# A convolution block on one core: where the depthwise tile and the residual are added in the dense stage, and what Pool does at two other places

## The chip, the cores and the metric

The kernel runs on one core of a Trainium2 chip. The metric is the device time of one launch in microseconds (us). Engines are named as the profile names them: PE is TensorE (PEld its weight loads), DVE is VectorE, ACT is ScalarE, POOL is GpSimd, and SP issues the DMAs.

## The reference

The input x has 16 images of 256 channels and 56 x 56 pixels. Each channel group of 8 is normalised over its image, then

```python
rep = silu(bn(conv3x3(xn)) + bn(conv1x1(xn)))
y = rep + depthwise7x7(xn, dw7) + depthwise7x7(xn, dwk)
out = x + silu(bn(y))
```

conv3x3 and conv1x1 are dense (256 to 256 channels) and are merged into one 3x3 kernel; the two depthwise kernels are merged too. Everything is in float32; products on PE are split into 16-bit high and low parts, three products for one.

## The kernel before

**Two stages, one after the other.** The first, `depthwise`, goes over 32 chunks of 8 channels with all 16 images: group statistics (DVE, with small products on PE for chunks 0 to 2, and with POOL from chunk 3 on: `ON_ARRAY = 3`), normalisation into strips (POOL), transposes on PE, high parts (ACT) and low parts (DVE), a banded product on PE, and its result goes to DRAM. The second, `dense`, goes over 16 images, 2 half images (`h`), 2 halves of the output channels (`c`): 64 tiles. It computes the 3x3 convolution by a transform over rows: six products of 18 matmuls each, 108 matmuls a tile.

**The dense stage's order is written out by hand**, in `image()` of each engine (PE L1349, ACT L1472, DVE L1656, SP L1325); the engines meet by semaphores alone, and each goes through its own list in order. In a tile `t` = (b, h, c):

- DVE: `transform(..., 0)` (L1572 to L1578) makes the first four of six planes of the next half image's input for channel half `c`; `add_depthwise` (L1644) adds the depthwise result of the tile before, t-1, to its activated rows; `pair(0)` (L1613, L1614) combines the first products of this tile; `transform(..., 1)` (L1581 to L1584); `take_low` for the first planes (L1591, 128x1680); `pair(2)` (L1618, L1619); `rows` (L1626, L1627); `add_residual` of tile t-1 (L1651); `take_low` for the last planes (L1591, 128x840); `finish_rows` (L1637).
- ACT: `activate_first` of t-1 (L1447, two instructions), `take_product(0)` (L1438), `take_high` (L1407), `activate_last` of t-1 (L1459), `take_product(2)` (L1438), `take_high` (L1407), and `normalise` (L1428, three instructions), which normalises the half image after the next for channels `c`.
- SP, for a half image: `load_x` (L1304, L1305: the half image that `normalise` reads, and its statistics), then for each tile `load_tile` (L1312, L1317: depthwise result and residual input) and `store` of the tile before (L1323), which waits for its residual.
- PE: products in the order 1, 2, 3, 4, 0, 5. The first product of a half image needs the low parts of both channel halves, the second of which is the last `take_low` of the tile before.

The last four tiles (image 15) normalise nothing more, and its second half prepares no input. Between the stages ("the passage") DVE and ACT prepare the first half image (L1543 to L1550), ACT normalises the second (L1428), and PE already works on tile 0.

Of the kernel before, what the change touches and what calls it, by code (L numbers as in the profile page):

```python
# [9 lines left out]
ALU = mybir.AluOpType  # L10
# [19 lines left out]
STRIPS = 4  # L30
# [25 lines left out]
EARLY = 3  # L56


ON_ARRAY = 3
LANES = 32  # L60
assert LANES % CC == 0

# [44 lines left out]
def build(nc, x, w3, g1, b1, m1, v1, w1, g2, b2, m2, v2, dw7, dwk, g3, b3, m3, v3, ident_d, perm_d, gmat_d, x_chunks,  # L107
# [17 lines left out]
    with root:  # L125
# [40 lines left out]
        @block.gpsimd  # L166
        def _(pool):
            first.pool(pool)

        @block.sync  # L170
        def _(sp):
# [75 lines left out]
def depthwise(nc, ctx, sb, sem, bank, pair, mem, weights, consts, dw7, dwk, xc, x3, vec_d, sc_d, dw_d, st_d):  # L247
# [105 lines left out]
    def is_step(n, k):  # L353
        return isinstance(n, int) and n == k
# [25 lines left out]
    def gpsimd(pool):  # L380
# [61 lines left out]
        nc.gpsimd.memset(ones16, 1.0).then_inc(w_ones, 1)  # L442
        for n in range(2):
            normalise(n, n, n)

        def step(n, m, s, r, q):
            if has(n, CHUNKS - 3):
# [151 lines left out]
    def tensor(pe):  # L599
# [101 lines left out]
        def step(n, m, s, r, q):  # L701
            for c in range(CC):
                convolve(n, s, c)

                if has(n, CHUNKS - 2) and c < BLOCKS:
                    for i in range(CELLS):
                        turn(n + 1, 1 - s, c, i)
                if is_step(n, 0):
                    if c == 1:
                        group_mean(2)  # L710
                    if c == 2:
                        group_var(2)
                if is_step(n, 3) and c == 1:
                    pe.wait_ge(q_var, ON_ARRAY)
                    pe.wait_ge(bn_loaded, 16 * 12)
                    pe.wait_ge(ident_loaded, 16)
                    nc.tensor.transpose(GS[:, ROWS:ROWS + 3 * 4 * CT], bn_rows[:], ident[0:3 * 4 * CT, 0:3 * 4 * CT]
                                        ).then_inc(bn_turned, 1)
                if n in SUM_STEPS and c == 1:
                    weight_sum(n, SUM_STEPS.index(n))  # L720
                if n in (15, 16) and c == 1:
                    weight_rows(n, n - 15)
# [9 lines left out]
    def scalar(act, prepare_high):  # L732
# [82 lines left out]
        def step(n, m, s, r, q):  # L815
            for c in range(CC):
                if has(n, CHUNKS - 2) and c < BLOCKS:
                    take_high(n + 1, 1 - s, c)
                take_conv(n, m, s, c)
                if is_step(n, 0) and c == 3:  # L820
                    group_std(2)
                if is_step(n, 4) and c == 0:
                    act.wait_ge(w_step, 2)
# [27 lines left out]
    def vector(dve):  # L851
# [14 lines left out]
        def stat_aggregate(s):  # L866
            nc.vector.bn_aggr(mv[:], bn[s][:].rearrange("p k v -> p (k v)")).then_inc(q_aggr, 1)
# [232 lines left out]
        def step(n, m, s, r, q):  # L1100

            for c in range(CC):
                if is_step(n, 0):
                    if c == 0:
                        stat_pieces_done(2)
                        stat_aggregate(0)
                    if c == 2:
                        stat_deviation(2, 1, 0)
                    if c == 3:
                        stat_variance(2)  # L1110
                        stat_scale(2, 0)
                    if c < EARLY:
                        stat_piece(0, 3, c)
# [75 lines left out]
def dense(nc, ctx, sb, sem, bank, banks, mem, x3, dw_d, st_d, out3):  # L1189
# [201 lines left out]
    def first_high(act, c, part):  # L1391
# [5 lines left out]
        nc.scalar.copy(U[0][:, 0, c, ks].rearrange("p k y x -> p (k y x)"),  # L1397
                       Uf[c][:, ks].rearrange("p k r -> p (k r)")).then_inc(done[c], 1)

    def high_part(act):  # L1400
        def take_high(k, h, c, half):


            act.wait_ge(u_ready[c], k * HALVES + half + 1)
            wait(act, full[ORDER[-1]], k * CT - CT)
            ks = MADE[half]
            nc.scalar.copy(U[h][:, 0, c, ks].rearrange("p k y x -> p (k y x)"),  # L1407
                           Uf[c][:, ks].rearrange("p k r -> p (k r)")).then_inc(u_high[c], 1)

        return take_high  # L1410
# [6 lines left out]
    def scalar(act):  # L1417
# [44 lines left out]
        for part in (1, 2):  # L1462
            for c in range(CT):
                first_high(act, c, part)
        for c in range(CT):
            normalise(0, 1, c)
        def image(b, more):
            for h in range(2):
                for c in range(CT):
                    before = previous(b, h, c)  # L1470
                    if before:
                        activate_first(*before)  # L1472
                    take_product(b, h, c, 0)
                    if more or h == 0:
                        take_high(b * 2 + h + 1, 1 - h, c, 0)
                    if before:
                        activate_last(*before)
                    take_product(b, h, c, 2)
                    if more or h == 0:
                        take_high(b * 2 + h + 1, 1 - h, c, 1)  # L1480
                    if more:
                        normalise(b + 1, h, c)
        images(act, image)
# [112 lines left out]
    def vector(dve):  # L1596
# [62 lines left out]
        def image(b, more):  # L1659
            for h in range(2):  # L1660
                for c in range(CT):
                    prepare = more or h == 0
                    k = b * 2 + h + 1
                    if prepare:
                        transform(k, 1 - h, c, 0)
                    if before := previous(b, h, c):
                        add_depthwise(*before)
                    pair(b, h, c, 0)
                    if prepare:
                        transform(k, 1 - h, c, 1)  # L1670
                        take_low(k, 1 - h, c, 0)
                    end = not prepare and c == 1
                    if before and end:
                        add_residual(*before)
                    pair(b, h, c, 2)
                    rows(b, h, c)
                    if before and not end:
                        add_residual(*before)
                    if prepare:
                        take_low(k, 1 - h, c, 1)  # L1680
                    if more or h == 0 or c == 0:
                        finish_rows(b, h, c)
        images(dve, image)
# [29 lines left out]
        last_residual(0)  # L1713
        last_residual(1)
        last_residual(2)
    stage.sync, stage.tensor, stage.scalar, stage.vector, stage.prepare_high = sync, tensor, scalar, vector, prepare_high
    return stage


# [33 lines left out]
```

## Time and profile before

| | us |
|---|---|
| median of 3 runs | 1653.86 (1646.86 to 1657.84) |
| the profiled execution's own time | 1650.67 |
| its span, first to last instruction | 1648.9 |
| the first stage, to about | 484 |
| PE busy in 40 slices | 9 in nearly all |

The busy lines say how full an engine is, not who waits for whom. A timeline row gives start and duration in us, the engine, the line of the kernel, the operation, out<-in with partitions x elements, the count of merged instructions, and in brackets the idle time of the engine just before and what ended it. A duration can overlap the next instruction's start by a tenth of a microsecond.

### The profile page before, as it was taken

Reading aid. Unit: us, or ns where it says so; the run is one execution under the profiler, and the core shown is the slowest. Engines: PE = TensorE matmul, PEld = TensorE weight load, DVE = VectorE, ACT = ScalarE, POOL = GpSimd, SP = SyncE. Lnnn points to the kernel's source line nnn. Section 1 sums busy time; section 2 is a strip of 40 time slices with the busy share of each in tenths; the row PEclk is TensorE's granted clock in tenths of the full one; section 3 lists DMA queues with packets and bytes.
Section 4 is the critical chain, followed back from the end, with each engine's and each line's share of the span. In section 5 each row is a group of like instructions: output and inputs, shape, how many; then the busy total and the mean of one; then the engine's idle time right before and its main releaser. Section 6 shows DMA issues by size and latency. Waiting matters only on the chain.

```text
span 1648.9 us, 31400 instructions
## 1 busy us (share of the span) xinstructions
PE 1605.5 (97%) x13117; PEld 1116.7 (68%) x13117; DVE 1503.7 (91%) x1945; ACT 958.0 (58%) x1149; POOL 257.3 (16%) x451
## 2 busy tenths in 40 slices
PE   4999999999998999999999999999999999999997
PEld 4999999999974555555555555555555555555554
DVE  7798888999899999999999999999999999999985
ACT  3677777777766555555554554555555455455533
POOL 2555555566630000000000000000000000000000
PEclk9999999999999999999999999999999999999999
DMA  8999999999874545445544544554554455454443
GB/s 262 255 333 327 297 311 270 314 291 294 228 247 169 190 158 199 176 158 180 211 183 171 203 159 158 199 210 164 184 190 158 172 204 197 158 202 173 158 146 128
DMA packets 130886, 345.79 MB, mean 210 GB/s; under 512 B 22816, under 2 KB 89656, under 8 KB 130744
## 3 DMA queue, kind: packets, MB, share of 16 engines
q1 hardware_dynamic: 130744, 343.78, 62.1%
q8 instruction: 103, 1.69, 0.4%
q14 instruction: 39, 0.32, 0.1%
HBM read 239.97 MB, written 103.78 MB: 208 GB/s over the span
## 4 chain that ended last, share of the span: by engine, by line
PE 91%; DVE 5%; issue 2%; ACT 1%; POOL 1%; DVEq 0%; POOLq 0%; ACTq 0%
PE banks L1383 67%; PE banks L649 14%; PE banks L627 9%; DVE high L924 2%; ACT high L743 0%; POOL mid L431 0%; DVE bn L860 0%; DVE high L1591 0%; DVE high L1065 0%; DVE high L1550 0%; DVE high L1627 0%; ACT mid L1428 0%; ACT high L1447 0%; ACT high L1492 0%; DVE high L1543 0%
## 5 line engine op out<-in xcount | busy, mean ns | idle before, releaser
L1383 PE MATMUL banks<-high,low 128*128 128x392 f16 x6912 | 1150.0, 328 | 8.0 <-DVE high L1591 6.2
L1383 PEld LDWEIGHTS banks<-high,low 128*128 128x128 f16 x6912 | 669.4, 97 | 488.3 <-DVE high L1591 6.5
L1447 ACT ACTIVATE high<-high,bias,scale 128x784 f32<-128x784 f32 x126 | 134.7, 1117 | 384.2 <-DVE high L1637 384.2
L649 PE MATMUL banks<-high 120*128 120x168 f16 (+3 forms) x4608 | 301.2, 219 | 3.6 <-DVE high L924 1.4
L649 PEld LDWEIGHTS banks<-high 120*128 120x128 f16 (+1 forms) x4608 | 294.0, 97 | 8.8 <-DVE high L924 1.6
L924 DVE TENSOR_TENSOR high<-banks,high 120x1024 f16<-120x1024 f32 x192 | 232.6, 1212 | 37.2 <-ACT high L743 36.7
L743 ACT CAST high<-banks 120x1024 f16<-120x1024 f32 x192 | 193.8, 1010 | 79.4 <-PE banks L627 79.3
L627 PE MATMUL banks<-turn,mid 128*120 128x128 f32 (+1 forms) x1536 | 208.6, 280 | 8.4 <-DVE high L924 5.2
L1407 ACT CAST high<-high 128x1680 f16<-128x1680 f32 x124 | 154.0, 1242 | 96.3 <-DVE high L1578 81.5
L1591 DVE TENSOR_TENSOR high<-high 128x1680 f16<-128x1680 f32 x124 | 181.4, 1463 | 0.0
L627 PEld LDWEIGHTS banks<-turn,mid 128*120 128x120 f32 (+1 forms) x1536 | 165.3, 136 | 10.3 <-DVE high L924 6.8
L431 POOL TENSOR_SCALAR mid<-low,neg,st 128x952 f32<-128x952 f32 (+1 forms) x126 | 158.7, 1275 | 0.0
L752 ACT ACTIVATE high<-banks,sc 128x392 f32<-128x392 f32 x256 | 147.8, 590 | 4.9 <-PE banks L649 2.9
L860 DVE BATCH_NORM_STATS2 bn<-low 128x6 f32<-128x448 f32 x224 | 131.7, 613 | 2.5 <-DMA low<-in_x_chunks 2.5
L1644 DVE TENSOR_TENSOR high<-high 128x1568 f32<-128x1568 f32 x63 | 112.3, 1782 | 4.3 <-ACT high L1447 4.3
L1459 ACT ACTIVATE high<-high,bias,fold 128x1568 f32<-128x1568 f32 x63 | 106.8, 1695 | 9.7 <-DVE high L1644 3.0
L1651 DVE TENSOR_TENSOR high<-high 128x1568 f32<-128x1568 f32 x63 | 112.4, 1783 | 0.0
L1637 DVE TENSOR_TENSOR high<-high,banks 128x784 f32<-128x784 f32 x63 | 61.1, 971 | 26.8 <-PE banks L1383 26.8
L1428 ACT ACTIVATE mid<-mid,stp 128x812 f32<-128x812 f32 (+1 forms) x96 | 80.1, 909 | 0.0
L1428 ACT ACTIVATE mid<-low,stp 128x812 f32<-128x812 f32 (+1 forms) x90 | 75.1, 907 | 0.0
L1572 DVE SCALAR_TENSOR_TENSOR mid<-mid 128x840 f32<-128x840 f32 x62 | 63.6, 1026 | 1.4 <-ACT mid L1428 1.4
L1626 DVE TENSOR_TENSOR high<-mid 128x784 f32<-128x784 f32 x64 | 62.4, 975 | 2.2
(138 smaller groups left out, 872.9 us busy)
## 6 DMA issues: line engine op xcount, KB each, us to landing
low<-in_x_chunks SPq DMA_DIRECT2D x64, 784.0 KB, 14.4
depthwise_out<-high SPq DMA_DIRECT2D x32, 1568.0 KB, 13.2
high<-depthwise_out SPq DMA_DIRECT2D x64, 784.0 KB, 7.4
high<-in_x SPq DMA_DIRECT2D x64, 784.0 KB, 8.7
out<-high SPq DMA_DIRECT2D x63, 784.0 KB, 3.8
high<-band_vectors SPq DMA_DIRECT2D x64, 450.0 KB, 8.4
low<-in_x SPq DMA_DIRECT2D x16, 1624.0 KB, 7.8
mid<-in_x SPq DMA_DIRECT2D x16, 1624.0 KB, 7.8
```

What stands on the lines that cost most here:

```text
L431: nc.gpsimd.tensor_scalar(dst, src, neg[s][:], st[s][:, 1:2], ALU.add, ALU.mult).then_inc(xp_ready, STRIPS // len(POOL_STRIPS) if n == 0 e ...
L627: last = nc.tensor.transpose(T[v % 2][0:size, i * P:(i + 1) * P], Xp[s][:, at:at + size], perm[:])
L649: last = nc.tensor.matmul(dst, D[s][0:size, zd, c, v, :], band[:, r0:r0 + y1 - y0, 0:SW], start=(v == 0 and j == 0), stop=(v == BLOCKS - 1 ...
L743: nc.scalar.copy(dst, src).then_inc(t_high, 1)
L752: nc.scalar.activation(Oc[s][:, c, :], A[c % ACC][:, 0:CELL][:, ::-1], ACT.Copy, scale=sc[:, n * CC + c:n * CC + c + 1]).then_inc(cv_free, 1)
L860: nc.vector.bn_stats(bn[q % 2][:, k, :], Xa[q][:, k * size:(k + 1) * size]).then_inc(q_pieces, 1)
L924: nc.vector.tensor_tensor(low, src, high, ALU.subtract).then_inc(t_low, 1)
L1383: last = nc.tensor.matmul(acc, wt[k][:, zw, ci, dx, c * P:(c + 1) * P], U[h][:, zx, ci, PLACE[k], :, 2 * dx:2 * dx + W], start=(n == 0), s ...
L1407: nc.scalar.copy(U[h][:, 0, c, ks].rearrange("p k y x -> p (k y x)"), Uf[c][:, ks].rearrange("p k r -> p (k r)")).then_inc(u_high[c], 1)
L1428: done = nc.scalar.activation(dst, src, ACT.Identity, bias=stp[h][:, c, 0:1], scale=stp[h][:, c, 1:2])
L1447: done = nc.scalar.activation(dst, src, ACT.Silu, bias=bias1[:, c:c + 1], scale=scale1[:, c:c + 1])
L1591: nc.vector.tensor_tensor(low, Uf[c][:, ks].rearrange("p k r -> p (k r)"), high, ALU.subtract).then_inc(u_low[c], 1)
```

## The change

Four things, all in the order of the lists:

1. In the dense stage, in tiles that prepare a next half image, DVE adds the depthwise tile of t-1 behind the last `take_low`, ahead of `finish_rows`, and the residual of t-2 (not t-1) behind the first `take_low`. ACT has `activate_last` of t-1 behind the second `take_high`, ahead of `normalise`. SP's list is the same.
2. At the passage, POOL normalises channel half 0 of the second half image; ACT has half 1 alone.
3. The statistics of chunk 2 go by POOL, as those of chunks 3 and later (`ON_ARRAY = 2`).
4. ACT takes the square root for chunk 2 one convolution earlier.

```diff
-ON_ARRAY = 3
+ON_ARRAY = 2
@@ first stage, POOL: after normalise(0), normalise(1)
+        group_parts(2)
+        group_variance(2, 0)
@@ first stage, PE
-                if is_step(n, 0):
-                    if c == 1:
-                        group_mean(2)
-                    if c == 2:
-                        group_var(2)
@@ first stage, ACT
-                if is_step(n, 0) and c == 3:
+                if is_step(n, 0) and c == 2:
                     group_std(2)
@@ first stage, DVE, step 0
+                    if c == 1:
+                        turn_stats(2)
                     if c == 2:
-                        stat_deviation(2, 1, 0)
+                        group_sums(2)
                     if c == 3:
-                        stat_variance(2)
+                        dve.wait_ge(st_stored[0], 16)
+                        dve.wait_ge(xp_ready, STRIPS)
                         stat_scale(2, 0)
@@ dense stage, new
+    def gpsimd(pool):
+        pool.wait_ge(mem.first_loaded[1], 32)
+        pool.wait_ge(u_ready[0], HALVES)
+        for i, (dst, src) in enumerate(normalised(xn[0], X[1], 0)):
+            done = nc.gpsimd.tensor_scalar(dst, src, stp[1][:, 0, 1:2], stp[1][:, 0, 0:1], ALU.mult, ALU.add)
+            if i == 2:
+                done.then_inc(xn_ready[0], 1)
@@ dense stage, ACT
-        for c in range(CT):
-            normalise(0, 1, c)
+        act.wait_ge(mem.first_loaded[1], 32)
+        normalise(0, 1, 1)
                     if more or h == 0:
                         take_high(b * 2 + h + 1, 1 - h, c, 0)
-                    if before:
+                    prepare = more or h == 0
+                    if before and not prepare:
                         activate_last(*before)
                     take_product(b, h, c, 2)
-                    if more or h == 0:
+                    if prepare:
                         take_high(b * 2 + h + 1, 1 - h, c, 1)
+                    if before and prepare:
+                        activate_last(*before)
                     if more:
                         normalise(b + 1, h, c)
@@ dense stage, DVE
                     if prepare:
                         transform(k, 1 - h, c, 0)
-                    if before := previous(b, h, c):
+                    before = previous(b, h, c)
+                    earlier = before and previous(before[2], before[1], before[3])
+                    waiting = earlier and (prepare or c == 0)
+                    if waiting and not prepare:
+                        add_residual(*earlier)
+                    if before and not prepare:
                         add_depthwise(*before)
                     pair(b, h, c, 0)
                     if prepare:
                         transform(k, 1 - h, c, 1)
                         take_low(k, 1 - h, c, 0)
+                    if waiting and prepare:
+                        add_residual(*earlier)
...
                     pair(b, h, c, 2)
                     rows(b, h, c)
-                    if before and not end:
+                    if prepare:
+                        take_low(k, 1 - h, c, 1)
+                    if before and prepare:
+                        add_depthwise(*before)
+                    if before and not prepare and not end:
                         add_residual(*before)
-                    if prepare:
-                        take_low(k, 1 - h, c, 1)
```

ACT in the dense stage before, from the first product's copy of a tile to that of the next (L1438 copies a product, L1407 makes high parts, L1459 is `activate_last`, L1428 `normalise`, L1447 `activate_first`):

```order
L1438 ACTIVATE mid<-banks1 128x392 [waits y_ready1,product_full1]
L1407 CAST high<-high 128x1680 [waits product_full5,u_ready1]
L1459 ACTIVATE high<-high,bias3,fold3 128x1568 [waits z_ready0]
L1438 ACTIVATE turn<-banks2 128x392 [waits y_ready1,product_full3]
L1407 CAST high<-high 128x840 [waits product_full5,u_ready1]
L1428 ACTIVATE mid<-mid,stp1 128x7x4x29 [waits u_ready1]
L1428 ACTIVATE mid<-mid,stp1 128x7x4x29
L1428 ACTIVATE mid<-mid,stp1 128x2x29
L1447 ACTIVATE high<-high,bias1,scale1 128x28x28 [waits out_stored1,y_ready1]
L1447 ACTIVATE high<-high,bias1,scale1 128x28x28
L1438 ACTIVATE mid<-banks0 128x392 [waits y_ready0,product_full1]
```

The same stretch in the changed kernel (L1450, L1419, L1471, L1440 and L1459 are the lines that L1438, L1407, L1459, L1428 and L1447 were):

```order
L1450 ACTIVATE mid<-banks1 128x392 [waits y_ready1,product_full1]
L1419 CAST high<-high 128x1680 [waits product_full5,u_ready1]
L1450 ACTIVATE turn<-banks2 128x392 [waits y_ready1,product_full3]
L1419 CAST high<-high 128x840 [waits product_full5,u_ready1]
L1471 ACTIVATE high<-high,bias3,fold3 128x1568 [waits z_ready0]
L1440 ACTIVATE mid<-mid,stp1 128x7x4x29 [waits u_ready1]
L1440 ACTIVATE mid<-mid,stp1 128x7x4x29
L1440 ACTIVATE mid<-mid,stp1 128x2x29
L1459 ACTIVATE high<-high,bias1,scale1 128x28x28 [waits out_stored1,y_ready1]
L1459 ACTIVATE high<-high,bias1,scale1 128x28x28
L1450 ACTIVATE mid<-banks0 128x392 [waits y_ready0,product_full1]
```

`activate_last`, which waits for `z_ready` (the depthwise tile added), now stands directly ahead of `normalise`, `activate_first` and the next tile's first product.

DVE in the dense stage before, from `pair(0)` of a tile to the next `transform`:

```order
L1613 TENSOR_TENSOR mid<-mid,banks0 128x392 [waits product_full2,product_free1,y_ready1]
L1614 TENSOR_TENSOR mid<-mid,banks0 128x392
L1581 TENSOR_TENSOR mid<-mid 128x840 [waits u_ready0]
...
L1591 TENSOR_TENSOR high<-high 128x1680 [waits u_high0]
L1618 SCALAR_TENSOR_TENSOR mid<-mid,banks1 128x392 [waits product_full4,product_free3]
L1619 SCALAR_TENSOR_TENSOR mid<-banks1,mid 128x392
L1626 TENSOR_TENSOR high<-mid 128x784 [waits rep_ready0,product_free4]
L1627 SCALAR_TENSOR_TENSOR high<-mid 128x784
L1651 TENSOR_TENSOR high<-high 128x1568 [waits xr_loaded1,f_ready1]
L1591 TENSOR_TENSOR high<-high 128x840 [waits u_high0]
L1637 TENSOR_TENSOR high<-high,banks2 128x2x392 [waits product_full5,product_full0,y_part0]
```

The same stretch in the changed kernel (L1667 is `add_residual`, L1660 `add_depthwise`, L1607 `take_low`):

```order
L1629 TENSOR_TENSOR mid<-mid,banks0 128x392 [waits product_full2,product_free1,y_ready1]
L1630 TENSOR_TENSOR mid<-mid,banks0 128x392
L1597 TENSOR_TENSOR mid<-mid 128x840 [waits u_ready0]
...
L1607 TENSOR_TENSOR high<-high 128x1680 [waits u_high0]
L1667 TENSOR_TENSOR high<-high 128x1568 [waits xr_loaded0,f_ready0]
L1634 SCALAR_TENSOR_TENSOR mid<-mid,banks1 128x392 [waits product_full4,product_free3]
L1635 SCALAR_TENSOR_TENSOR mid<-banks1,mid 128x392
L1642 TENSOR_TENSOR high<-mid 128x784 [waits rep_ready0,product_free4]
L1643 SCALAR_TENSOR_TENSOR high<-mid 128x784
L1607 TENSOR_TENSOR high<-high 128x840 [waits u_high0]
L1660 TENSOR_TENSOR high<-high 128x1568 [waits dwt_loaded1,rep_ready1]
L1653 TENSOR_TENSOR high<-high,banks2 128x2x392 [waits product_full5,product_full0,y_part0]
```

The residual waits for another tile (`f_ready0`, that of t-2), and the depthwise tile stands at the end. `pair(0)` waits for `product_free1`, which ACT's first product copy gives.

## Rows read from the trace of the kernel before

**Rows 1.** Busy time in the dense stage, 560 to 1563.2 us, of each engine.

```profile
560.00:1563.20 1003.20, 1003.20 (x6050) 585.14 (x6048) 944.41 (x1065) 538.02 (x561) 0.00 (x0) 1.00 0.50 182
```

**Rows 2.** Timeline of DVE, one dense tile and the next one's start (columns: above).

```profile
799.45 1.02 DVE L1572 SCALAR_TENSOR_TENSOR mid<-mid 128x840 f32<-128x840 f32 x1
...
803.29 1.78 DVE L1644 TENSOR_TENSOR high<-high 128x1568 f32<-128x1568 f32 x1
...
805.00 0.55 DVE L1613 TENSOR_TENSOR mid<-mid,banks 128x392 f32<-128x392 f32 x1
...
805.94 1.02 DVE L1581 TENSOR_TENSOR mid<-mid 128x840 f32<-128x840 f32 x1
...
808.02 1.90 DVE L1591 TENSOR_TENSOR high<-high 128x1680 f16<-128x1680 f32 x1
...
810.48 0.56 DVE L1618 SCALAR_TENSOR_TENSOR mid<-turn,banks 128x392 f32<-128x392 f32 x1 [0.56 <-PE banks L1383]
...
813.33 1.78 DVE L1651 TENSOR_TENSOR high<-high 128x1568 f32<-128x1568 f32 x1
815.03 1.02 DVE L1591 TENSOR_TENSOR high<-high 128x840 f16<-128x840 f32 x1
...
816.48 0.97 DVE L1637 TENSOR_TENSOR high<-high,banks 128x784 f32<-128x784 f32 x1 [0.43 <-PE banks L1383]
...
817.37 1.02 DVE L1572 SCALAR_TENSOR_TENSOR mid<-mid 128x840 f32<-128x840 f32 x1
```

**Rows 3.** Timeline of ACT in the same tile.

```profile
799.57 2.14 ACT L1447 ACTIVATE high<-high,bias,scale 128x784 f32<-128x784 f32 x2 [6.05 <-DVE high L1637]
...
801.62 0.47 ACT L1438 ACTIVATE mid<-banks 128x392 f32<-128x392 f32 x1
...
805.11 1.70 ACT L1459 ACTIVATE high<-high,bias,fold 128x1568 f32<-128x1568 f32 x1
...
808.93 2.50 ACT L1428 ACTIVATE mid<-low,stp 128x812 f32<-128x812 f32 x3
```

**Rows 4.** Timeline of SP behind that tile's residual, and the next normalisation on ACT.

```profile
815.14 0.34 SPq L1323 DMA_DIRECT2D out<-high  x1
815.58 0.38 SPq L1304 DMA_DIRECT2D mid<-in_x  x1
816.00 0.96 SPq L1305 DMA_DIRECT2D stp<-gn_stats  x1
...
826.85 2.51 ACT L1428 ACTIVATE mid<-mid,stp 128x812 f32<-128x812 f32 x3
```

**Rows 5.** Landing of line 1304's 30 loads, and of line 1305's.

```profile
DMA to landing us min/median/max: 6.4/7.8/8.0
```

```profile
DMA to landing us min/median/max: 6.4/7.8/9.3
```

**Rows 6.** Timeline of the passage: DVE, ACT and PE.

```profile
496.40 4.88 ACT L1428 ACTIVATE mid<-mid,stp 128x812 f32<-128x812 f32 x6
...
498.91 1.03 DVE L1572 SCALAR_TENSOR_TENSOR mid<-mid 128x840 f32<-128x840 f32 x1 [1.35 <-ACT mid L1428]
...
512.27 1.02 DVE L1572 SCALAR_TENSOR_TENSOR mid<-mid 128x840 f32<-128x840 f32 x1
...
527.21 1.02 DVE L1591 TENSOR_TENSOR high<-high 128x840 f16<-128x840 f32 x1
...
528.29 17.00 PE L1383 MATMUL banks<-high,low 128*128 128x392 f16 x85 [6.16 <-DVE high L1591]
```

**Rows 7.** Timeline of POOL: two normalisations of a first half image.

```profile
465.45 7.23 POOL L479 TENSOR_SCALAR mid<-low,stp 128x812 f32<-128x812 f32 x6 [0.57 <-DMA stp<-gn_stats]
```

**Rows 8.** Two-microsecond stretches; after PE, PEld, DVE, ACT, POOL: PEclk, DMA share, GB/s.

```profile
38.00:40.00 2.00, 1.01 (x8) 1.01 (x9) 1.97 (x7) 0.53 (x2) 0.00 (x0) 0.73 0.96 273
...
528.00:530.00 2.00, 1.71 (x6) 0.84 (x7) 2.00 (x4) 0.85 (x1) 0.00 (x0) 0.50 1.02 326
```

**Rows 9.** Timeline of the start, chunk 2's statistics: PE and DVE.

```profile
38.99 0.58 PE L609 MATMUL banks<-dev,turn 128*128 128x1 f32 x2 [2.00 <-DVE dev L878]
...
44.56 0.17 DVE L910 RECIPROCAL newton<-std 128x1 f32<-128x1 f32 x1 [3.38 <-ACT std L758]
```

More of the change, by code:

```diff
@@ L168, in _ @@
             first.pool(pool)
+            second.pool(pool)
         @block.sync
@@ L1676, in image @@
                     rows(b, h, c)
-                    if before and not end:
-                        add_residual(*before)
                     if prepare:
                         take_low(k, 1 - h, c, 1)
+                    if before and prepare:
+                        add_depthwise(*before)
+                    if before and not prepare and not end:
+                        add_residual(*before)
                     if more or h == 0 or c == 0:
@@ L1715, in vector @@
         last_residual(2)
-    stage.sync, stage.tensor, stage.scalar, stage.vector, stage.prepare_high = sync, tensor, scalar, vector, prepare_high
+    stage.pool, stage.sync, stage.tensor, stage.scalar = gpsimd, sync, tensor, scalar
+    stage.vector, stage.prepare_high = vector, prepare_high
     return stage
```

## The prediction

> **What bounds the kernel now.** I read the busy lines by stretch first: from 560 to 1563 us PE is busy for all of 1003.20 us at full clock, in 6050 matmuls of 166 ns, while DVE works 944 us, 94% [rows 1]. So the dense stage runs at PE's pace, and no faster order on DVE or ACT can shorten it; it can only be made longer. Then the timeline of one tile: DVE comes to the same place every 17.92 us (799.45, 817.37) and waits 0.56 and 0.43 us in it, both times for PE [rows 2]. Its slack is 1.0 us a tile. ACT looks half idle, but 6.05 us of its idle time stand in one piece, in front of `activate_first`, waiting for DVE's `finish_rows` [rows 3]. A gap in one piece is room only for what needs nothing that comes later. Last the passage and the start, where PE does wait: 6.16 us for the last low parts of tile 1 [rows 6], at a granted clock of 0.50, the 1.2 GHz level, behind it [rows 8], and 2.00 us for chunk 2's deviation [rows 9].
>
> **Start, chunk 2's statistics (a gain of 4 us, bounds 0 and 6).** PE no longer waits 2.00 us, loses its 0.58 us instruction, and the clock, at 0.73 in the stretch behind that wait, need not fall [rows 8, 9]; DVE's 3.38 us wait for the square root shrinks as ACT takes it one convolution earlier. All of it would be some 6 us; nothing, if DVE's new wait for POOL's sums replaces the old one. I take 4, nearer the upper end, since PE is busy from there on and carries it along. That `group_std` blocks ACT until POOL is done is the risk in it.
>
> **Passage (a gain of 4.5 us at PE's second half image).** POOL takes a normalisation: 7.23 us for two, so 3.6 us for one [rows 7], at the same time as ACT does its half, 4.88 / 2 = 2.4 us [rows 6]. DVE's 1.35 us wait goes: tile 0 begins at 497.56, not 498.91. It takes 13.36 us as before (498.91 to 512.27), so tile 1 begins at 510.92. Bounds: DVE slowed or POOL late, 0; all of it, 1.35. In tile 1 the low parts come without depthwise tile (1.70) and residual (1.70) ahead of them: 3.84 + 0.94 + 2.08 + 1.82 + 2.85 + 1.02 = 12.55 us by the tile rows [rows 2], and stand at 523.5 where the old ones ended at 528.2 [rows 6]. PE's gap falls from 6.16 to 1.4 us, and the half clock behind it goes too, which cost 17.00 - 85 x 0.166 = 2.9 us [rows 6]. If PE still set the pace, this would be worth 4.8 + 2.9 = 7.7 us. What takes the pace away from it comes now.
>
> **Dense stage, the new loop.** In the new order DVE's `add_depthwise` ends late in a tile. ACT stands waiting for it in front of `activate_last`, and behind that in its list stand `normalise`, `activate_first` and the first product of the next tile; DVE's `pair(0)` of the next tile waits for that copy, and everything up to the next `add_depthwise` stands behind `pair(0)`. That closes a ring. I add it up from starts to starts (an instruction starts about 0.09 us before its predecessor ends). ACT: `activate_last` 1.61, `normalise` 2.41, `activate_first` 2.05, product 0.47, and 0.07 for two handovers, 6.61 us [rows 3]. DVE: `pair(0)` 0.94, `transform` 2.08, low parts 1.82, residual 1.70, `pair(2)` and `rows` 2.85, low parts 0.94, depthwise 1.78, 12.11 us [rows 2]. The ring is 18.72 us, PE's tile 17.92. Meanwhile DVE has only `finish_rows` and `transform`, 0.89 + 3.84 = 4.73 us, to fill ACT's 6.61: the work on DVE is the same as before, its order is what costs 1.9 us of waiting in a tile.
>
> **Dense stage, the load.** SP's list is unchanged, and `load_x` stands behind the store of the tile whose residual comes later now. Before, the store is issued at 815.14, the x load 0.44 and its statistics 0.86 later, and `normalise` reads them at 826.85 [rows 4], while they land 7.8 us after their issue, at 823.8 [rows 5]: 3 us to spare. Now that residual ends 0.94 + 2.08 + 1.82 + 1.78 = 6.62 us behind `pair(0)` of the very tile in which `normalise` wants the data; they are there 0.03 + 0.86 + 7.8 = 8.69 us later, ACT would be free after 5.49 + 0.04 + 1.61 = 7.14. It waits 1.55 us, in every second tile. That way round is 6.62 + 8.69 + 2.41 + 2.05 + 0.47 + 0.04 = 20.28 us. The unknown is the landing: 6.4 to 9.3 us in the rows [rows 5]; I take 7.8, the median, because the same transfers stand around it in the queue as before.
>
> The Trainium skill, "DMA: Bandwidth & Descriptors", section "Anatomy of one DMA", gives for one DMA 2.0 us plus bytes / 436 GB/s (fitted for the path through GpSimd), which for this load of 1.66 MB is an estimate of 5.8 us. By it the wait would be gone and the sum that of the first rival below, 1689; the trace has 7.8 us for the same load, and this decides.
>
> **The sum.** A half image takes 20.28 + 18.72 = 39.00 us instead of 35.84: 3.16 more. PE begins half image 1 at 523.5; `pair(0)` of tile 2 comes at 510.92 + 3.84 + 10.41 + 6.61 = 531.78 (10.41 is the DVE part without a residual), that of tile 3 at 552.06, the low parts for half image 2 at 562.5. Before, by 528.29 + 2.9 + 35.84, they were needed at 567.0. So 4.5 us are gained there, 8.5 with the start. From then on 28 half images (2 to 29, those behind which ACT still normalises) lose 3.16 each: 88.5 us. In image 15 there is no normalisation in the ring (16.3 us), PE leads again, and the end is as it was; the last tiles have one residual (1.70 us) more on a DVE that has no input to prepare there. Removed DVE waits, SP's other loads (needed a tile later) and the stores (two half tiles before `activate_first` needs the buffer) cost nothing. Net 88.5 - 8.5 = 80 us: 1650.67 + 80 = 1730.7 for the profiled execution; the median of the runs lies 3.2 above it, which gives **1734 us**, 4.8% slower.
>
> **Rivals.**
>
> *The load is in time* (17%). If it lands within 6.2 us, only the ring is left: 2 x 18.72 = 37.44, 1.60 more per half image, 28 x 1.60 = 44.8, less the 8.5 and the 1.55 that tile 3 then comes earlier, 35 us: 1689. For it: the 6.4 us at the low end of the rows [rows 5]. Against it: 7.8 is the median and 8.0 the highest of thirty x loads. The page named above would have it so, by its estimate.
>
> *Load and clock are worse* (14%). The store, the x load and the next tile's loads go out close together, and if x or its statistics land at 9.3 us [rows 5], each of 29 half images loses 1.5 more: 1777. PE now has a gap of 3.2 us per half image; the clock fell behind a wait of 2.00 us at the start [rows 8, 9]. PE at half clock for some microseconds eats its own gap, and would delay `pair(0)` by some 0.7 us: 28 x 0.7 = 20, 1753.
>
> *PE keeps the pace* (7%), the other side. ACT's part of the ring has to come down from 6.61 to 5.8 us, at which the ring is PE's 17.92. The place is the gap of 6.05 us [rows 3]: were `normalise` in it free of the late wait (its input there, ACT ahead of DVE by 2.4 us), the ring would be 16.3. Then start and passage are pure gain: 4 + 7.7, 1642, 0.7% faster. Against it: the order rows show `normalise` directly behind the wait for `z_ready`, and ACT goes through its list in order.
>
> *The forecast* has the remaining 62%.
>
> **How the numbers follow.** The forecast's own spread is 15 us each way (0.3 us of landing, 0.2 us in the ring, 4 at the start). The range of 1686 to 1766 holds it, most of the first rival, and the second up to the clock case and part of the load's; it leaves out about 18%. A difference of 1% (16.5 us) is about what a measurement of this kernel can tell from no change. Slower by over 1% is the forecast and the first two rivals, 0.90 (I keep some back for an error in the ring); the third lies mostly within 1%, 0.06, and with a full gain at the start above it, 0.04.
>
> **What would show it.** In the changed profile: DVE waits for ACT's product copy before `pair(0)`, 1.9 us in one tile and 3.4 in the next; ACT waits about 1.5 us for the x load or its statistics in every second tile, and for `add_depthwise` in each; PE waits some 3.2 us per half image for the last low parts; DVE's busy share falls to about 87%. A tile pair of 35.8 us would prove the ring wrong; one of 37.4 the load. A PE gap at the passage above 3 us would make the passage's part wrong, and PE reaching the dense stage no earlier than before the start's.

## The result

The changed kernel takes 1752.47 us (median of 4 runs, 1750.74 to 1758.46) where the kernel before takes 1652.11 (4 runs). The ratio is 1.0613, with a 95% interval of 1.0586 to 1.064: 6.1% slower. The forecast was 1734 (1686 to 1766), slower. The profiled execution took 1752.73, 22 us more than the 1730.7 of the sum. The median is 18.5 us above the forecast: more than the 15 us that the forecast gave itself, and inside its range. A single execution below, 1767.73 us in experiment 4, ran at a lower clock than the others (0.947) and counts in no ratio.

The page of the changed kernel: engines, then the chain that ended last.

```profile
span 1750.9 us, 31401 instructions
PE 1635.1 (93%) x13113; PEld 1122.1 (64%) x13113; DVE 1499.6 (86%) x1943; ACT 936.9 (54%) x1146; POOL 264.6 (15%) x463
...
PE 32%; DVE 28%; DMA 17%; issue 13%; ACT 7%; SPq 2%; POOL 0%; DVEq 0%; POOLq 0%; ACTq 0%
```

PE still looks like the bound by its share, but it is on the chain for a third of the time only. The rest goes round through DVE, ACT and the DMA of the next half image. Only POOL has more work than before (264.6 us against 257.3); all have gaps.

Busy time from 543.8 to 1602.0 us, the stretch in which the ring turns (the stretch's length, then PE, PEld, DVE, ACT, POOL, PEclk, DMA share, GB/s):

```profile
543.80:1602.00 1058.20, 990.47 (x5795) 566.56 (x5794) 901.52 (x1023) 500.83 (x539) 0.00 (x0) 0.97 0.46 166
```

PE was busy for the whole stretch before [rows 1]; here it stands idle for 68 us and at a mean clock of 0.97, and DVE is down from 94% to 85%.

The timeline of one turn and the next (excerpt: rows of ACT, DVE, PE's weight loads and SP):

```profile
902.78 1.70 ACT L1471 ACTIVATE high<-high,bias,fold 128x1568 f32<-128x1568 f32 x1 [8.12 <-DVE high L1660]
...
906.04 2.51 ACT L1440 ACTIVATE mid<-low,stp 128x812 f32<-128x812 f32 x3 [1.56 <-DMA stp<-gn_stats]
...
908.45 2.08 ACT L1459 ACTIVATE high<-high,bias,scale 128x784 f32<-128x784 f32 x2
910.43 0.47 ACT L1450 ACTIVATE mid<-banks 128x392 f32<-128x392 f32 x1
...
910.99 0.56 DVE L1629 TENSOR_TENSOR mid<-mid,banks 128x392 f32<-128x392 f32 x1 [3.52 <-ACT mid L1450]
...
915.84 1.79 DVE L1667 TENSOR_TENSOR high<-high 128x1568 f32<-128x1568 f32 x1
...
921.33 1.78 DVE L1660 TENSOR_TENSOR high<-high 128x1568 f32<-128x1568 f32 x1
921.47 23.50 PEld L1385 LDWEIGHTS banks<-high,low 128*128 128x128 f16 x143 [1.94 <-DVE high L1607]
...
923.15 1.70 ACT L1471 ACTIVATE high<-high,bias,fold 128x1568 f32<-128x1568 f32 x1 [8.12 <-DVE high L1660]
...
924.75 2.50 ACT L1440 ACTIVATE mid<-low,stp 128x812 f32<-128x812 f32 x3
...
927.15 2.09 ACT L1459 ACTIVATE high<-high,bias,scale 128x784 f32<-128x784 f32 x2
...
929.13 0.49 ACT L1450 ACTIVATE mid<-banks 128x392 f32<-128x392 f32 x1
...
929.71 0.56 DVE L1629 TENSOR_TENSOR mid<-mid,banks 128x392 f32<-128x392 f32 x1 [1.86 <-issue]
...
934.56 1.79 DVE L1667 TENSOR_TENSOR high<-high 128x1568 f32<-128x1568 f32 x1
...
936.37 0.34 SPq L1325 DMA_DIRECT2D out<-high  x1
...
936.83 0.38 SPq L1306 DMA_DIRECT2D mid<-in_x  x1
...
937.57 0.67 SPq L1307 DMA_DIRECT2D stp<-gn_stats  x1
...
945.62 2.49 ACT L1440 ACTIVATE mid<-mid,stp 128x812 f32<-128x812 f32 x3 [2.05 <-DMA stp<-gn_stats]
```

Read it as a ring. `add_depthwise` (L1660) releases `activate_last` (L1471); behind it ACT goes through `normalise` (L1440), `activate_first` (L1459) and the product copy (L1450), and only then can `pair(0)` (L1629) start, which leads to the next L1660. From 910.99 to 929.71 are **18.72 us**, as worked out from [rows 2, 3]. PE's tile is 17.92. In the turn with a load in it ACT stands 1.56 us in front of L1440. Where [rows 3] had one gap of 6.05 us in front of `activate_first`, there is one of 8.12 in front of `activate_last`, and nothing but work from there to the product copy. At the bottom is why the load is late: the residual (L1667) ends at 936.35, the store (L1325) waits for it, and the x load and its statistics (L1306, L1307) are issued only behind the store; `normalise` waits 2.05 us for them.

The waits of the whole execution (who waited for whom; total, times, longest):

```profile
DVE mid L1629 <- issue: 96.3, 32, 5.0
...
PE banks L1385 <- DVE high L1607: 75.3, 30, 4.6
...
DVE mid L1629 <- ACT mid L1450: 70.2, 27, 4.2
...
ACT mid L1440 <- DMA stp<-gn_stats: 53.1, 29, 3.1
```

I read the first and the third as the same wait, for ACT's product copy: under both names it lasts about 1.9 us in one tile and 3.5 us or more in the next. Why the profile gives two names is not shown.

The two places outside the ring: the passage (POOL, DVE, PE), and in the first stage PE's wait for a load of band vectors and ACT's waits for stores.

```profile
496.69 5.73 POOL L1408 TENSOR_SCALAR mid<-mid,stp 128x812 f32<-128x812 f32 x3 [20.59 <-DVE high L1559]
```

```profile
497.62 1.80 DVE L1559 SCALAR_TENSOR_TENSOR high<-mid 128x840 f32<-128x840 f32 x1
...
502.45 1.03 DVE L1588 SCALAR_TENSOR_TENSOR mid<-mid 128x840 f32<-128x840 f32 x1 [0.30 <-POOL mid L1408]
...
536.70 0.56 DVE L1629 TENSOR_TENSOR mid<-mid,banks 128x392 f32<-128x392 f32 x1 [1.89 <-issue]
...
557.03 0.56 DVE L1629 TENSOR_TENSOR mid<-mid,banks 128x392 f32<-128x392 f32 x1 [3.49 <-issue]
```

```profile
40.75 0.15 DVE L908 RECIPROCAL newton<-std 128x1 f32<-128x1 f32 x1
```

```profile
48.64 1.57 PE L652 MATMUL banks<-high 120*128 120x84 f16 x18 [2.77 <-DMA high<-band_vectors]
```

```profile
ACT high L750 <- DMA depthwise_out<-high: 6.7, 4, 2.8
```

Chunk 2's scale comes at 40.75 instead of 44.56 [rows 9], 3.8 us earlier, as forecast. Then PE runs into a load that has not landed, and later ACT into stores; the first stage ends 3 us later than before. At the passage POOL needs 5.73 us, not half of 7.23 [rows 7], and while it works DVE's L1559 takes 1.80 us where its fellow a moment earlier took 1.03; DVE's wait is 0.30 instead of 1.35 [rows 6], but the whole is no earlier: from PE's first dense product to `pair(0)` of tile 0 are 19.19 us, where they were 18.73.

### The profile page after: what moved, and what is told of

Read it like the earlier page. It is cut to its first block, busy times and chain, and to the rows that moved or that the text cites. A ratio compares the mean times of both kernels' runs of the same rounds, so it can differ in the third digit from the quotient of the medians.

```text
span 1750.9 us, 31401 instructions
## 1 busy us (share of the span) xinstructions
PE 1635.1 (93%) x13113; PEld 1122.1 (64%) x13113; DVE 1499.6 (86%) x1943; ACT 936.9 (54%) x1146; POOL 264.6 (15%) x463
## 4 chain that ended last, share of the span: by engine, by line
PE 32%; DVE 28%; DMA 17%; issue 13%; ACT 7%; SPq 2%; POOL 0%; DVEq 0%; POOLq 0%; ACTq 0%
DMA stp<-gn_stats 13%; PE banks L1385 12%; PE banks L652 12%; PE banks L630 8%; DVE high L1607 6%; DVE high L1667 6%; ACT mid L1440 3%; DVE mid L1597 3%; ACT high L1459 2%; DMA depthwise_out<-high 2%; DVE high L1643 2%; DVE high L1660 2%; DVE high L1600 2%; DVE mid L1629 1%; DVE mid L1630 1%
## 5 line engine op out<-in xcount | busy, mean ns | idle before, releaser
L1385 PE MATMUL banks<-high,low 128*128 128x392 f16 x6912 | 1179.0, 333 | 78.0 <-DVE high L1607 75.3
L1471 ACT ACTIVATE high<-high,bias,fold 128x1568 f32<-128x1568 f32 x63 | 106.8, 1696 | 496.6 <-DVE high L1660 496.6
L1419 ACT CAST high<-high 128x1680 f16<-128x1680 f32 x124 | 153.7, 1239 | 87.3 <-DVE high L1600 82.1
L1607 DVE TENSOR_TENSOR high<-high 128x1680 f16<-128x1680 f32 x124 | 181.6, 1465 | 0.0
L1629 DVE TENSOR_TENSOR mid<-mid,banks 128x392 f32<-128x392 f32 x64 | 36.0, 563 | 167.5 <-issue 96.3
L1459 ACT ACTIVATE high<-high,bias,scale 128x784 f32<-128x784 f32 x126 | 132.0, 1097 | 11.4 <-DVE high L1653 11.4
L1660 DVE TENSOR_TENSOR high<-high 128x1568 f32<-128x1568 f32 x63 | 112.5, 1786 | 2.4 <-ACT high L1459 2.4
L1667 DVE TENSOR_TENSOR high<-high 128x1568 f32<-128x1568 f32 x63 | 112.5, 1786 | 0.9 <-ACT high L1471 0.9
L1440 ACT ACTIVATE mid<-mid,stp 128x812 f32<-128x812 f32 (+1 forms) x93 | 77.6, 911 | 29.3 <-DMA stp<-gn_stats 29.3
L1440 ACT ACTIVATE mid<-low,stp 128x812 f32<-128x812 f32 (+1 forms) x90 | 75.2, 910 | 23.9 <-DMA stp<-gn_stats 23.9
```

The costliest lines, as they stand in the source:

```text
L1385: last = nc.tensor.matmul(acc, wt[k][:, zw, ci, dx, c * P:(c + 1) * P], U[h][:, zx, ci, PLACE[k], :, 2 * dx:2 * dx + W], start=(n == 0), s ...
L1440: done = nc.scalar.activation(dst, src, ACT.Identity, bias=stp[h][:, c, 0:1], scale=stp[h][:, c, 1:2])
L1459: done = nc.scalar.activation(dst, src, ACT.Silu, bias=bias1[:, c:c + 1], scale=scale1[:, c:c + 1])
L1607: nc.vector.tensor_tensor(low, Uf[c][:, ks].rearrange("p k r -> p (k r)"), high, ALU.subtract).then_inc(u_low[c], 1)
L1667: nc.vector.tensor_tensor(rep[c][:], rep[c][:], xr[c][:], ALU.add).then_inc(sum_ready[c], 1)
```

## The experiments

All ratios are to the kernel before, run on the same chip alongside.

**1. The new order in the dense stage alone** (`d_order`): the changed kernel with the other three edits undone (excerpt).

```diff
-ON_ARRAY = 2
+ON_ARRAY = 3
...
-            second.pool(pool)
...
-        act.wait_ge(mem.first_loaded[1], 32)
-        normalise(0, 1, 1)
+        for c in range(CT):
+            normalise(0, 1, c)
```

> The kernel before with the new order of DVE and ACT in the dense stage alone; start and passage as before. If the ring of 18.72 us and the late x load carry the loss, a half image takes 39.4 us as in the changed kernel and the whole comes to 1745 to 1752 us: the changed kernel's 1752 less up to 5 us, by which its first stage ended later and POOL's normalisation came late. If a good part of the loss lies in the first stage or in POOL at the passage (the rival), it comes to 1735 or less.

Measured: 1749.37 us, ratio 1.0593 (1.0554 to 1.0633). The whole loss is in this edit, within the 0.4% of the interval; from tile 0's `pair(0)` to the end this kernel takes 1244.1 us and the changed one 1244.6. The rival falls.

**2. Chunk 2's statistics by POOL, and the square root one convolution earlier, alone** (`d_start`), in the kernel before.

> The kernel before with chunk 2's statistics by POOL (and the square root a convolution earlier) alone. My prediction had 4 us of gain. The changed kernel's trace shows chunk 2 ready 3.8 us earlier, but PE then waiting 2.8 us for a load of band vectors, and later ACT waiting 6.7 us in all for stores of depthwise results. If DMA sets the pace of the first stage, this kernel is within 3 us of the kernel before, on either side; if the gain is real and something else ate it in the changed kernel, it is 3 to 4 us faster.

Measured: 1647.69 us over 12 runs, ratio 0.9973 (0.9957 to 0.999): by the ratio 4.5 us faster, by the medians 2.8, and the interval goes from 1.7 to 7.1. There is a gain, and 4 us is within what it can be. The trace of this run shows no waits of ACT for stores in the first stage. Such waits differ from trace to trace: none before, 6.7 us in the changed kernel's profile, 12.6 in the next experiment's, whose first stage is the old one. PE's wait for band vectors is another matter: it stands in seven of the eight kernels with the new start (0.8 to 3.1 us, not in this one), and in none with the old, where in experiment 3 the weight loads alone wait for 0.3 us.

**3. POOL at the passage alone** (`d_pool`).

> The kernel before with POOL normalising one channel half at the passage, alone. By the changed kernel's trace POOL takes 5.7 us for it, not the 3.6 that I took, and DVE's 1.35 us wait is not removed but is about as long or is spent in slower DVE instructions. So 0 to 1 us slower than before. By my prediction, 1.35 us faster, and PE's gap shorter by as much.

Measured: 1651.19 us, ratio 1.0000 (0.9981 to 1.0019). Nothing, to 3 us. In its trace, as in the changed kernel's, the instruction of DVE that overlaps POOL's work takes 1.80 us (L1554 at 502.01); in experiment 1, where POOL is idle there, it takes 1.03 (L1547 at 492.96). One line of its waits, in a first stage without any edit:

```profile
ACT high L753 <- DMA depthwise_out<-high: 12.6, 6, 3.4
```

**4. The new order in tile 1 alone** (`b_pass`, and again as `b_pass2`), in the kernel before: low parts ahead of the depthwise tile, `activate_last` behind `normalise`, tile 0's residual in tile 2.

```diff
-                    if before := previous(b, h, c):
+                    before = previous(b, h, c)
+                    second = b * 4 + h * 2 + c == 1
+                    if before and not second:
                         add_depthwise(*before)
...
                         take_low(k, 1 - h, c, 0)
+                    if b * 4 + h * 2 + c == 2:
+                        add_residual(0, 0, 0, 0)
...
-                    if before and not end:
+                    if before and not end and not second:
                         add_residual(*before)
                     if prepare:
                         take_low(k, 1 - h, c, 1)
+                    if second:
+                        add_depthwise(*before)
```

> The kernel before, with the new order in tile 1 alone: its low parts ahead of the depthwise tile and the residual of tile 0, which is added in tile 2. If the passage is worth what the prediction said without POOL's part, PE's gap falls from 6.2 to 2.8 us, the clock does not fall, and the kernel is 4 to 6 us faster (3.4 of gap and up to 2.9 of clock). If the clock falls behind a gap of 2.8 us too, 3 us; if the gap before was only PE's own slack, nothing.

Measured: 1652.74 us, ratio 1.0003 (0.9985 to 1.002). The trace read below is that of the second run.

> Again the kernel before with the new order in tile 1 alone. Its first run gave no difference in time, though the kernel with the new order, early x load and early normalisation went from tile 0's first pair to the end in 1140.0 us, against 1146.1 before. What I expect now of the stretch from tile 0's pair to the end: 1140 to 1142. The whole time: 4 to 6 us faster if the first stage ends as early as before; if it does not, the trace shows ACT waiting for stores of depthwise results in the first stage, by as much.

Measured: 1650.75 us, ratio 0.9997 (0.9986 to 1.0007), and 1146.0 us from tile 0's pair to the end, as before the change (1146.1). Both expectations missed. The trace of the second run, PE and then ACT:

```profile
522.35 36.00 PE L1383 MATMUL banks<-high,low 128*128 128x392 f16 x216 [2.77 <-DVE high L1594]
```

```profile
545.73 2.50 ACT L1428 ACTIVATE mid<-mid,stp 128x812 f32<-128x812 f32 x3 [11.36 <-DMA stp<-gn_stats]
```

PE's gap at the passage is 2.77 instead of 6.16 us and its clock stays at 1.00, as forecast. But the residual of tile 0, now in tile 2, holds back a store on SP, and with it an x load: ACT waits 11.36 us for it, and PE has a new gap of 4.1 us a half image later. By the trace the late load gives the whole gain back, with a PE clock of 0.52 in the two microseconds behind the new gap; the same edit with an early load was not run. Such a wait stands once here, and 29 times in the changed kernel.

**5. The changed kernel with the x load a tile earlier** (`a_load`): SP issues it behind the loads of a half image's second tile, ahead of the store that waits.

```diff
-                if more:
-                    for c in range(CT):
-                        sp.wait_ge(xn_ready[c], b * 2 + h + 1)
-                    load_x(b + 1, h)
+                if b == 0 and h == 0:
+                    next_x(0, 0)
                 for c in range(CT):
                     load_tile(b, h, c)
+                    if c == 1:
+                        next_x(b + h, 1 - h)
                     if before := previous(b, h, c):
                         store(*before)
```

`next_x(b, h)` holds the wait and the load that were removed.

> The changed kernel with SP issuing each x load one tile earlier (behind the loads of the second tile of a half image, ahead of the store that waits for the late residual). Ring and load theory: ACT's wait for the x load goes (53 us in 29 pieces), both tiles of a half image take 18.72 us, 37.44 instead of 39.4, and 28 half images give 55 to 60 us: about 1695. If the ring alone is a story and PE's clock or slower instructions set the pace (the rival), the load's removal gives less than 25 us: above 1727.

Measured: 1689.35 us, ratio 1.0224 (1.0203 to 1.0245). All waits of `normalise` for a load are gone, and both tiles of a half image take 18.71 to 18.75 us. Three `pair(0)` of its timeline:

```profile
905.99 0.56 DVE L1634 TENSOR_TENSOR mid<-mid,banks 128x392 f32<-128x392 f32 x1 [1.86 <-issue]
...
924.72 0.56 DVE L1634 TENSOR_TENSOR mid<-mid,banks 128x392 f32<-128x392 f32 x1 [1.88 <-issue]
...
943.47 0.56 DVE L1634 TENSOR_TENSOR mid<-mid,banks 128x392 f32<-128x392 f32 x1 [1.90 <-issue]
```

So of the 100 us the load was worth 63. What is left, 37 us above the kernel before, is the ring less what start and passage gain: experiment 7, in which the ring is gone as well, is 47.5 us faster than this one.

**6. The changed kernel with `normalise` ahead of `activate_last`** (`a_norm`), and SP as in the changed kernel.

```diff
-                    if before and prepare:
-                        activate_last(*before)
                     if more:
                         normalise(b + 1, h, c)
+                    if before and prepare:
+                        activate_last(*before)
```

> The changed kernel with ACT's normalise ahead of activate_last, so that it stands no longer behind the depthwise tile; SP as in the changed kernel. The ring falls from 18.72 to 16.3 us, below PE's 17.92. But the late x load now delays activate_last as well: 6.62 + 8.69 + 2.41 + 1.61 + 2.05 + 0.47 + 0.04 = 21.9 us in the tile that waits for it, and 16.85 in the other (DVE's own work): 38.75, hardly less than 39.0. Ring and load theory: 1740 to 1750. If the ring alone caused the loss and the load were hidden (the rival), it would be back at PE's pace, about 1650.

Measured: 1741.09 us, ratio 1.0551 (1.0518 to 1.0585). The 2.41 us are out of the ring, and hardly anything is won: the load now holds up `activate_last` as well. Most tiles with the load take 21.9 us, as worked out, the others 16.8 to 16.95.

```profile
936.92 2.51 ACT L1440 ACTIVATE mid<-mid,stp 128x812 f32<-128x812 f32 x3 [11.73 <-DMA stp<-gn_stats]
```

**7. Both edits** (`a_both`).

> Both edits: x load a tile earlier and normalise ahead of activate_last. Ring and load theory: nothing is left above PE's 17.92 us a tile; the passage's gain stays (a gap of some 2 us instead of 6.2, and the clock does not fall, 5 to 7 us), the first stage may be up to 3 us later. 1643 to 1652 us, so the same as or a little faster than the kernel before. If anything else in the new order costs (clock, stores, SBUF contention), it stays above 1660.

Measured: 1641.80 us, ratio 0.9937 (0.9921 to 0.9953): faster than both kernels. Busy time in the stretch of [rows 1], and PE at the passage:

```profile
560.00:1563.20 1003.20, 1003.20 (x6049) 585.07 (x6048) 940.14 (x1066) 526.32 (x561) 0.00 (x0) 1.00 0.49 181
```

```profile
521.83 38.49 PE L1390 MATMUL banks<-high,low 128*128 128x392 f16 x231 [2.17 <-DVE high L1611]
```

PE leads again, at 17.92 us a tile, and the gap at the passage is 2.17 instead of 6.16 us with no fall of the clock. From tile 0's pair to the end it is 1140.0 us, 6.1 less than before. Each edit alone gives 63 and 11 us, both together 111: the two paths lie side by side, and removing one shows the other.

**8. More ACT work inside and outside the ring** (`a_again`, `b_again`): two small activations behind every normalisation, in the changed kernel and in the kernel before. Their result is not used.

```diff
                     if more:
                         normalise(b + 1, h, c)
+                        again()
```

> The changed kernel with two small activations more (128x256 from a constant into a free tile, about 0.4 us each with their wait, so 0.8 to 0.9 us) behind every normalisation on ACT, whose result nobody uses. ACT is busy for only 54% of the span. Ring theory: they stand in the ring and lengthen every one of some 58 tiles by their full length: 46 to 52 us slower than the changed kernel, 1800. By busy shares (the rival), nothing: ACT has room, 1752.

> The same two small activations (0.77 us together in the changed kernel's trace) behind every normalisation, but in the kernel before. There ACT's late waits stand outside any ring: its idle time in front of activate_first (6 us a tile) takes them up. Ring theory: same time as the kernel before, within 0.3%. If added ACT work costs as such (the rival), 40 to 46 us slower, as in the changed kernel, where it cost 40.

Measured: 1792.69 us in the changed kernel, 40 us more than without them; 1650.35 us in the kernel before, ratio 0.9999 (0.9988 to 1.001). In the changed kernel the tiles without a load went from 18.73 to 19.48 us, nearly by what the pair takes (0.77 us from its start to the next one's). From tile 0's `pair(0)` to the end its trace has 44.4 us more; of the other 4 us between this and the medians' 40 the first stage can account, which ended earlier in this kernel's trace than in the changed kernel's. The expectation of 46 to 52 was too high because I took 0.8 to 0.9. Before, the same work shortens ACT's one gap, from 6.05 to 5.3 us, and nothing else:

```profile
810.67 0.85 ACT L1439 ACTIVATE sc<-ident 128x256 f32<-128x256 f32 x2
816.82 2.13 ACT L1457 ACTIVATE high<-high,bias,scale 128x784 f32<-128x784 f32 x2 [5.30 <-DVE high L1648]
```

**9. Sum of the parts** (`b_pass_start`): experiments 2 and 4 together, in the kernel before.

> The kernel before with the order of tile 1 and with chunk 2's statistics by POOL, nothing else. By the sum of the parts (4 to 6 us at the passage, 3 to 4.5 at the start, which alone measured 0.9973): 1640 to 1645 us, like the kernel with early load and early normalisation (1641.8). If that kernel owes its gain to its order in all tiles, this one stays at 1647.

Measured: 1647.39 us, ratio 0.9982 (0.9972 to 0.9992). A miss, for the reason found in 4: the tile 1 edit brings its own late load (1145.9 us from tile 0's pair to the end, as before the change). The start's gain is there, the passage's is not.

**10. Experiment 7 without POOL at the passage** (`a_both_nopool`).

> The kernel with early x load and early normalisation, but both normalisations of the passage on ACT as before, POOL idle there. POOL's alone measured no difference (1.000); here too: 1641 to 1643 us, against 1641.8 with POOL. If POOL's 5.7 us are what DVE waits for, 1 to 2 us faster; if ACT's half is, 1 us slower.

Measured: 1643.78 us, ratio 0.9957 (0.9941 to 0.9974). The interval overlaps that of experiment 7 (0.9937), so whether POOL's normalisation brings anything stays open. By the traces PE's gap is 2.8 us without it and 2.2 with it.

## Why the prediction was right, and where it was not

- **The ring**: right in mechanism and size. 18.72 us forecast, 18.71 to 18.76 measured; inside it an added 0.77 us costs 40 us in all, outside it nothing (experiment 8).
- **The load**: right in mechanism, undersized. A load turn was put at 20.28 us. The shortest 18 take 20.28 to 20.42, but 11 of the 29 take 20.66 to 21.85, and ACT's waits sum to 53.1 us, 1.83 each instead of 1.55. The failing term is "I take 7.8, the median": the statistics land up to 9.4 us after their issue in this trace, and a wait is set by each landing, not by the middle one. The range of landings in [rows 5] had shown as much. From tile 3 to tile 59, 28 half images, the stretch is 11 us longer than the sum had it (1102.99 us measured, 1092.0 forecast), 10.5 of them in the tiles with a load.
- **The start**: there is a gain (experiment 2), of a size that fits 4 us and is not known better than 1.7 to 7.1. In the profiled execution it was not there: the first stage lost 3 us where 4 were to be gained. Most of that belongs to the one execution, since tile 0's `pair(0)` comes at 506.30 in it and at 499.7 to 502.5 in the four kernels of experiments 5 to 8 with the same first stage. The waits for stores are no part of the change, as a kernel with the old first stage has them too (experiment 3). PE's wait for band vectors is: once chunk 2's scale is early, PE runs into that load, and the sum put this at nothing. What it costs alone was not tried.
- **The passage**: POOL's term missed: 5.73 us for 3.6, and the gain of 1.35 us was a loss of about 0.5. Half of a time measured at another place was the wrong row. The low parts ahead of depthwise tile and residual did what was forecast: without POOL's part the sum had a gap of 1.4 + 1.35, about 2.8 us, and it is 2.77 in experiment 4. With POOL it was to be 1.4; it is 2.16 us here and 2.17 in experiment 7.
- **The end**: PE enters its last four tiles behind a gap of 3.99 us; the clock is at 0.53 in the two microseconds behind it, and from there to the end are 80.4 us, where the sum had the old 78.4. So 2 us were lost.
- Together 7 (start) + 2 (passage) + 11 (load) + 2 (end) = 22 us, which is the difference between sum and measurement. The 3.2 us that the forecast added, because the median of the runs had been above the profiled execution, were not there (1752.47 against 1752.73); that is why the median missed by 18.5 only.
- **The rivals**: "The load is in time" was put at 1689; with the load really in time it is 1689.35 (experiment 5). "PE keeps the pace" was put at 1642; with both ties cut it is 1641.8 (experiment 7). The price of the loop was right (28 half images in 1049.1 us, 1048.3 forecast). That the totals agree within a microsecond is luck in part: tile 0's `pair(0)` came 3.5 and 2.3 us later than forecast, and the 3.2 us between median and profiled execution, which were not there, made up for it.
- **The clock rival**: "Load and clock are worse" had a price of 1753 for PE's clock, next to the measured 1752.47, and the numbers meet by chance. It wanted `pair(0)` delayed by a slow PE in each half image. But each of the 29 tiles with a load, less ACT's own wait for the load in it, takes 18.78 to 18.83 us; and PE's stretches at half clock lie in the tiles without a load, which take 18.71 to 18.76 us with them and without them (18.72 behind the gap of 3.08 us, 18.74 behind that of 1.35). Of its other half, a landing at the upper end, some came true: not 1.5 us in each half image, but 0.4 on average.
- **The estimate from the skill**: by the section "Anatomy of one DMA" of the page "DMA: Bandwidth & Descriptors" of the Trainium skill the load was estimated at 5.8 us. That did not hold here: the x loads land after a median of 7.8 us again.
- **What would show it**: DVE's share was to be 87%, it is 86; its waits in front of `pair(0)` 1.9 and 3.4 us, they are 1.86 and 3.52; PE's gap 3.2 per half image, it is 2.5 on average (75.3 us in 30), mostly in turns between 3 us or more and 1.4 to 2.2, since PE behind most of the long gaps runs at half clock for a while, works longer and has a shorter gap next.

## What to carry to other kernels

Before an instruction is moved to a later place, follow what stands behind its waiter on every queue, the DMA queue too, until the path comes back to the start; sum the ring from starts to starts and compare it with the bound engine's period. Slack on a busy line (DVE 6%, ACT nearly half) says nothing of it: here 2.4 us of normalisation were free on one side of a wait and cost 0.8 us a tile on the other. And when an order moves a consumer later, move the loads that are queued behind its store, or they arrive late as well: two ties that hide each other have to be cut together.

## What the runs showed of the hardware

Two-microsecond stretches of the changed kernel, behind PE gaps of 3.08 us (ending at 567.52), of 1.35 us (ending at 606.56) and of 2.16 us (ending at 1198.49); PEclk stands behind POOL's column:

```profile
568.00:570.00 2.00, 2.00 (x9) 0.97 (x7) 2.00 (x3) 0.80 (x1) 0.00 (x0) 0.53 1.06 386
...
608.00:610.00 2.00, 2.00 (x14) 1.16 (x12) 2.00 (x4) 1.76 (x2) 0.00 (x0) 1.00 1.01 412
...
1200.49:1202.49 2.00, 2.00 (x8) 0.92 (x7) 2.00 (x3) 2.00 (x2) 0.00 (x0) 0.50 0.84 349
```

Behind the gap of 3.08 us nearly the whole stretch is at the 1.2 GHz level (9 matmuls touch it instead of 14), behind that of 1.35 us none. The length of the gap alone does not decide: behind 2.16 us at 1198.49 the clock fell to 0.50, behind 2.16 us at the passage (528.43) and behind 2.77 us in experiment 4 it stayed at 1.00. In the loop the lower clock cost nothing, as PE waited anyway; at the end it cost 2 us.

POOL's three instructions of a normalisation took 5.73 us at the passage, beside DVE instructions that read two float32 tensors, where two of them took 7.23 together in the first stage. L1559 on DVE took 1.80 instead of 1.03 us, and so does its like in experiments 3 and 7, where POOL works beside it, and not in experiment 1, where POOL is idle. So POOL's work slows DVE; that DVE slows POOL is likely by the 5.73 us, and was not tried by itself. Through what they meet was not tried either.
